# Grouped-query attention in split precision: four passes written out, and the high parts of the staged weights made by GpSimd

## The edit

The loops over the passes become four written-out passes on every engine, so `it` is a plain number throughout. For every weight behind those of the first group's start, the cast to the high part moves from VectorE to GpSimd, which does it right ahead of its own subtraction; the tables that placed the casts on VectorE fall away, and so does `weights_at`. The waits move with the casts.

```diff
-UNIT_AT = {2: (0, 1), 3: (1, 4), 4: (0, 3)}
-WO_AT = {1: (0, 0), 5: (7,), 6: (6,)}
@@ on every engine (sp, pool, act, dve, pe)
-            with pe.Fori(0, PASSES - 1) as it:
-                one_pass(it, False)
-            one_pass(PASSES - 1, True)
+            for it in range(PASSES):
+                one_pass(it, it == PASSES - 1)
@@ GpSimd
             def split_unit(it, gl, u):
 
                 n = it * (UNITS * PAIR) + UNITS * gl + u
+                if not (isinstance(it, int) and it == 0 and gl == 0):
+                    pool.wait_ge(projected, job_index(it, gl - 1, 1, u) + 1)
+                    pool.wait_ge(stage_loaded[u % 2], stage_count(it * PAIR + gl, u))
+                    pool.tensor_copy(w_hi[:, u], unit_stage(u)).then_inc(w_hi_done, 1)
                 pool.wait_ge(w_hi_done, n + 1)
                 pool.tensor_tensor(w_lo[:, u], unit_stage(u), w_hi[:, u].bitcast(F32),
                                    ALU.subtract).then_inc(w_split, 1)
 
             def split_wo(it, gl, h):
                 n = it * (R * PAIR) + R * gl + h
+                if h >= 2 and not (isinstance(it, int) and it == 0 and gl == 0):
+                    pool.wait_ge(out_projected, it * STEPS + gl * NT)
+                pool.wait_ge(wo_split, n)
+                pool.wait_ge(stage_loaded[h % 2], stage_count(it * PAIR + gl, UNITS + h))
+                pool.tensor_copy(wo_hi[:, wo_slot(gl, h), :], stage[:, h % 2, :]).then_inc(wo_hi_done, 1)
                 pool.wait_ge(wo_hi_done, n + 1)
                 s = wo_slot(gl, h)
                 pool.tensor_tensor(wo_lo[:, s, :], stage[:, h % 2, :],
@@ VectorE
-            def weights_at(it, ls, place, in_final):
-
-                gl, i = divmod(ls, NT)
-                for n, u in enumerate(SPLIT_UNITS.get(i, ()) if not in_final else ()):
-                    if place == UNIT_AT[i + 1][n]:
-
-                        dve.wait_ge(projected, job_index(it, gl, 1, u) + 1)
-                        unit_hi(it, gl + 1, u)
-                for n, (dg, h) in enumerate(SPLIT_WO.get(i, ())):
-                    if place == WO_AT[i + 1][n] and not (in_final and dg):
-
-                        if not (isinstance(it, int) and it == 0 and ls == 0):
-                            dve.wait_ge(out_projected, it * STEPS + ls)
-                        rows_hi(it, gl + dg, h)
-
@@ in softmax_at of VectorE
-                        weights_at(it, ls, place, in_final)
-
```

More of the change, by code:

```diff
@@ L406, in one_pass @@
                         load_wo(it * PAIR + gl + 1, h)
-            with sp.Fori(0, PASSES - 1) as it:
-                one_pass(it, False)
-            one_pass(PASSES - 1, True)
+            for it in range(PASSES):
+                one_pass(it, it == PASSES - 1)
             for i in range(NT):
@@ L511, in one_pass @@
                             rope(it, *job, cos=staged(it, *job))
-            with pool.Fori(0, PASSES - 1) as it:
-                one_pass(it, False)
-            one_pass(PASSES - 1, True)
+            for it in range(PASSES):
+                one_pass(it, it == PASSES - 1)
         @block.scalar
@@ L686, in one_pass @@
                     softmax_at(n + 3)
-            with act.Fori(0, PASSES - 1) as it:
-                one_pass(it, False)
-            one_pass(PASSES - 1, True)
+            for it in range(PASSES):
+                one_pass(it, it == PASSES - 1)
         @block.vector
@@ L957, in one_pass @@
                     softmax_at(n + 2)
-            with dve.Fori(0, PASSES - 1) as it:
-                one_pass(it, False)
-            one_pass(PASSES - 1, True)
+            for it in range(PASSES):
+                one_pass(it, it == PASSES - 1)
         @block.tensor
```

## The computation

```python
xn = _layernorm(x, axis=-1)
q = hidden_states @ Wq + bq        # hidden_states is xn here
k = hidden_states @ Wk + bk
v = hidden_states @ Wv + bv
q = _rope(q, pos); k = _rope(k, pos)
scores = jnp.einsum('bgrsd,bgtd->bgrst', qg, k) / jnp.sqrt(jnp.float32(D))
scores = jnp.where(causal[None, None, None], scores, jnp.finfo(scores.dtype).min)
probs = jax.nn.softmax(scores, axis=-1)
ctx = jnp.einsum('bgrst,bgtd->bgrsd', probs, v)
return ctx @ Wo + bo
# the routed term
low = jnp.einsum('bsd,hrd->bshr', x, A)
out = jnp.einsum('bshr,hor,bsh->bso', low, B, scores)   # scores = H * softmax(router logits)
x = x + _L0_attn_ref(xn, ...) + _L0_ffn_ref(xn, ...)
```

## Where the time went without the edit

| what | value |
|---|---|
| median time | 1069.55 us |
| profiled execution, time / span | 1073.73 us / 1071.9 us |
| TensorE busy (matmul) | 1025.9 us, 96% |
| ScalarE busy | 728.4 us, 68% |
| VectorE busy | 689.3 us, 64% |
| GpSimd busy | 562.2 us, 52% |
| granted TensorE clock, mean | 0.992 |
| DMA, mean | 26 GB/s |

### One profiled run, no edit

The page is one execution under the profiler, slowest core; times in us unless marked ns, Lnnn a source line. Parts: engine busy times, 40 slices in busy tenths (PEclk is TensorE's granted clock), DMA queues, the critical chain, the costliest instruction groups (busy, mean ns, idle before and its releaser), DMA issues.

```text
span 1071.9 us, 16817 instructions
## 1 busy us (share of the span) xinstructions
PE 1025.9 (96%) x5272; PEld 850.4 (79%) x5272; DVE 689.3 (64%) x1406; ACT 728.4 (68%) x1375; POOL 562.2 (52%) x450
## 2 busy tenths in 40 slices
PE   6799999999998999999998999999999999999997
PEld 5668888788887888878887888878888888887875
DVE  6957756576655766466654766657666576756664
ACT  3447777676866667676874767767776776767764
POOL 2878373673636725386444846367364772637000
PEclk9899999999999999999999999999999999999999
DMA  5110100010000110011000010001000010000000
GB/s 188 40 40 21 40 20 1 20 41 30 12 2 22 40 30 11 1 40 40 11 10 18 25 40 20 2 20 40 20 21 1 30 31 30 11 1 21 20 20 20
DMA packets 33677, 28.21 MB, mean 26 GB/s; under 512 B 1840, under 2 KB 26928, under 8 KB 33584
## 3 DMA queue, kind: packets, MB, share of 16 engines
q1 hardware_dynamic: 32336, 25.43, 8.0%
q10 hardware_dynamic: 1248, 1.62, 0.4%
HBM read 24.95 MB, written 2.10 MB: 25 GB/s over the span
## 4 chain that ended last, share of the span: by engine, by line
PE 85%; DVE 7%; ACT 4%; issue 3%; DMA 0%; DVEq 0%; ACTq 0%
PE turn L1141 11%; PE proj L999 7%; PE proj L1001 7%; PE proj L1000 7%; PE ctx L1171 6%; PE score L1027 6%; PE ctx L1175 6%; PE ctx L971 6%; PE ctx L1173 6%; PE score L1029 6%; PE score L1028 6%; PE ctx L972 5%; PE ctx L973 5%; ACT probs_odd L556 1%; DVE ctx_lo L696 1%
## 5 line engine op out<-in xcount | busy, mean ns | idle before, releaser
L696 DVE TENSOR_TENSOR pT_lo<-turn,pT_hi 128x512 fp32r<-128x512 f32 x288 | 194.9, 687 | 153.0 <-ACT pT_hi L655 152.3
L655 ACT ACTIVATE pT_hi<-turn 128x512 fp32r<-128x512 f32 x288 | 165.1, 594 | 101.7 <-PE turn L1141 101.1
L718 DVE TENSOR_REDUCE neg_max<-score 128x1 f32<-128x128 f32 (+7 forms) x256 | 194.0, 758 | 8.7
L999 PE MATMUL proj<-xT_hi,w_hi 128*128 128x512 f32 x372 | 150.5, 405 | 3.5 <-DVE xT_lo L696 1.9
L1001 PE MATMUL proj<-xT_hi,w_lo 128*128 128x512 f32 x372 | 147.4, 396 | 0.0
L1000 PE MATMUL proj<-xT_lo,w_hi 128*128 128x512 f32 x372 | 147.1, 395 | 0.0
L1027 PE MATMUL score<-kT_hi,qT_hi 128*128 128x512 f32 (+2 forms) x384 | 137.2, 357 | 9.8 <-ACT probs_odd L556 7.6
L431 POOL TENSOR_TENSOR wo_lo<-stage,wo_hi 128x512 fp32r<-128x512 f32 x30 | 39.1, 1312 | 190.0 <-DVE wo_hi L734 190.0
L1171 PE MATMUL ctx<-pT_hi,v_hi 128*128 128x512 f32 x288 | 130.5, 453 | 3.4 <-DVE pT_lo L696 2.6
L1029 PE MATMUL score<-kT_hi,qT_lo 128*128 128x512 f32 (+2 forms) x384 | 131.7, 343 | 0.0
L1028 PE MATMUL score<-kT_lo,qT_hi 128*128 128x512 f32 (+2 forms) x384 | 131.2, 342 | 0.0
(11 more groups left out here) (99 smaller groups left out, 2108.5 us busy)
## 6 DMA issues: line engine op xcount, KB each, us to landing
stage<-wq SPq DMA_DIRECT2D x32, 256.0 KB, 2.8
stage<-wo SPq DMA_DIRECT2D x32, 256.0 KB, 2.6
acc<-x SPq DMA_DIRECT2D x4, 512.0 KB, 6.4
stage<-wk SPq DMA_DIRECT2D x8, 256.0 KB, 2.7
stage<-wv SPq DMA_DIRECT2D x8, 256.0 KB, 2.9
out<-acc SPq DMA_DIRECT2D x8, 256.0 KB, 2.0
cos_sb<-cos_t ACTq DMA_DIRECT2D x1, 512.0 KB, 5.4
sin_sb<-sin_t ACTq DMA_DIRECT2D x1, 512.0 KB, 6.2
```

What stands on the lines that cost most here:

```text
L696: return dve.tensor_tensor(out_lo, src_ps, hi.bitcast(F32), ALU.subtract)
L718: dve.tensor_reduce(neg_max[:, h:h + 1], o, AX.X, ALU.max, negate=True).then_inc(max_done, 1)
L999: pe.matmul(o[:, :], w_hi[:, unit, k, :], xT_hi[:, k, cols], start=(k == 0), stop=False)
```

## A guess before measuring

TensorE, busy 96% of the span, was taken to bound the kernel. Loop returns -8, step 0 casts -5.5, low parts elsewhere -1.5 and later rotary embeddings +1 sum to -14 us, giving 1055.5 us, range 1046 to 1064.

## Measured

Run time went down by 1.3%.

The changed kernel takes 1057.07 us (median of 4 runs, 1057.00 to 1057.59) against 1070.42 us for the kernel before (median of 4, 1068.68 to 1071.34, a fourth run added to the three above): 13.35 us less, a ratio of 0.9873 with a 95% interval of 0.9853 to 0.9892. The forecast was 1055.5 us with a range of 1046 to 1064.

The account below looks back on a forecast made before the run.

Parts of the forecast that it names:

- Each return of the loop costs 3.8 us: At the loop's two returns: 2.1 us of standstill plus 1.7 us at a low clock each, 7.6 us, taken as 8.
- late softmax work: Entering the restarted step after a loop return with it may add a little, so 7.6 us is taken as 8.
- The two casts in step 0 hold up the exponentials and the context's low part, 5.5 us: Step 0 of each group: without VectorE's two casts TensorE waits less, 8 groups at 0.7 us, about 5.5 us saved.
- Less delay of the low parts elsewhere, 1.5 us: Outside step 0's casts: low parts of the turned blocks are delayed less, which may save 1.5 us.
- GpSimd has room for the casts, at a price of 1 us: GpSimd takes some 72 casts, at most about 90 us; later rotary embeddings in steps 1 to 3 may cost 1 us.
- The rival, that GpSimd fills up and ScalarE stands still for its buffers: Short steps: ScalarE waits for rotary buffers, TensorE loses 3 us in each of 8 groups, about 1080 us; slower given 0.04.

## Review

### Why the prediction was right, and where a step of it was wrong

The change made the kernel 13.35 us faster (1070.42 to 1057.07 us) where 14 us were forecast. The total was met by luck in part: the loop's returns were priced rightly, but a term of 5.5 us was not there and others made up for it. The main cause is the loop: with the passes written out and every cast left on VectorE, the median fell from 1071.78 to 1063.86 us, and in the profiled runs the stretch from the first step's output to the last one's fell from 989.67 to 979.63 us, 10.0 of the 14.4 us that the whole change takes off it. The rest comes from the six casts of projection weights per group in steps 1 to 3: with them alone put back on VectorE in the changed kernel the stretch grew from 975.31 to 979.82 us.

**"Each return of the loop costs 3.8 us": right.** The prediction took 2.1 us of standstill and 1.7 us for a stretch at a granted clock of 0.57 behind it, twice, 7.6 us, raised to 8 for late softmax work. The two steps behind a return fell from 14.50 and 14.62 us to 10.65 and 10.62, together 7.85 us. These lines of the kernel before show the standstill and the slow matmuls behind it (the loop's end, TensorE):

```profile
321.26 0.39 PE L1000 MATMUL proj<-xT_lo,w_hi 128*128 128x512 f32 x1
...
321.49 0.39 PE L1001 MATMUL proj<-xT_hi,w_lo 128*128 128x512 f32 x1
...
323.92 0.67 PE L1141 MATMUL turn<-ident,probs_even 128*128 128x128 f32 x4 [2.04 <-issue]
...
324.74 0.63 PE L1000 MATMUL proj<-xT_lo,w_hi 128*128 128x512 f32 x1
325.17 0.63 PE L1001 MATMUL proj<-xT_hi,w_lo 128*128 128x512 f32 x1
```

Matmuls of 512 columns start 0.23 us apart at 321 us and 0.43 us apart at 325 us: the granted clock of 324 to 328 us was 0.57, near the lower of its two levels (1.2 of 2.4 GHz), after 2 us without work. With no standstill there is no such stretch: the same place after the change runs at 1.00. Around this return, the queues that bring instructions were at work (DMA of the kernel before, 318 to 326 us):

```profile
DMA packets 6, 0.07 MB, mean 8 GB/s; under 512 B 0, under 2 KB 0, under 8 KB 0
...
q8 instruction: 2, 0.03, 1.6%
q14 instruction: 4, 0.03, 1.4%
```

Six packets in 8 us, and six again in the 8 us around the second return (574 to 582 us), against 93 in 1072 us over the whole span; after the change the whole count is 74, and the same place (309 to 325 us) has none. The Trainium skill, "Runtime: NRT & Kernel Launch", section "Instruction fetch mechanics", says that a taken branch to a place outside of the instructions at hand forces a fetch before the engine can go on. The packets agree with that rule; that the fetch is what the 2.04 us wait for was not isolated.

**What the loop cost besides: missed.** The prediction saw only the returns. The loop cost another 2.2 us net. In step 1 of every second group it cost 0.92 us each (38.98 to 36.23 us for three), of which steps 2 and 3 gave 1.7 us back; 1.25 us more lay in steps 4 and 7, about 0.1 us in each, and their cause was not read. In that step 1 a cast of VectorE started 0.52 us behind the instruction before it instead of 0.08, began just as GpSimd took up its next instruction, and took 1.55 us instead of 0.63; the context's low part came late behind it, and TensorE waited 0.64 us for that. What delays its start inside the loop shows in the profile only as "issue"; that it is the work on waits that hold a loop counter was not shown.

**"The two casts in step 0 hold up the exponentials and the context's low part, 5.5 us": wrong, it is nothing.** The step took a neighbour in time for a cause. With the casts of the output weights alone put back on VectorE the stretch took 975.01 us against 975.31, and TensorE's wait for the exponentials is 7.6 us in 8 waits before and after the change. Its wait for the context's low part did fall, from 8.3 us in 9 waits to 6.4 in 6, but it fell as far with only the passes written out. The two casts took 0.75 us from 198.63 us on, in the kernel before; the low part of the context, which needs the high part that ScalarE writes, started in that kernel as soon as this was there:

```profile
198.66 0.60 ACT L670 ACTIVATE ctx_hi<-ctx 128x512 fp32r<-128x512 f32 x1 [0.29 <-PE ctx L1175]
...
199.30 0.69 DVE L696 TENSOR_TENSOR ctx_lo<-ctx,ctx_hi 128x512 fp32r<-128x512 f32 x1
```

The casts filled idle time; after the change VectorE sits idle there instead:

```profile
195.91 0.69 DVE L700 TENSOR_TENSOR ctx_lo<-ctx,ctx_hi 128x512 fp32r<-128x512 f32 x1 [0.57 <-ACT ctx_hi L675]
```

The wait for the exponentials goes back to ScalarE's own order, which the change doesn't touch. After the change, the row maximum that the exponential needs is done at 197.27 us, but ScalarE works for the rotary embedding until 197.64:

```profile
196.36 1.28 ACT L554 ACTIVATE rot<-straight 64x512 f32<-64x512 f32 x2
...
196.85 0.42 DVE L722 TENSOR_REDUCE neg_max<-score 128x1 f32<-128x256 f32 x1
...
197.67 0.47 ACT L561 ACTIVATE probs_odd<-score,neg_max 128x256 f32<-128x256 f32 x1
...
198.29 0.38 PE L1013 MATMUL score<-kT_hi,qT_hi 128*128 128x256 f32 x1 [0.94 <-ACT probs_odd L561]
```

**"Less delay of the low parts elsewhere, 1.5 us": the mechanism was right and the size wrong, 4.3 to 4.5 us.** With the casts of the projection weights alone put back on VectorE, the first cast of step 2 in each of seven groups stood ahead of the low part of a turned block, TensorE waited 0.53 us for that in the group looked at, and each step 2 took 0.6 us longer; over the whole kernel that wait rose from 1.2 us in 8 waits to 5.0 us in 15. The reason why a cast of 0.42 us of work does this was not in the prediction: VectorE's casts and copies from SBUF to SBUF are held by an instruction that GpSimd is running. At the same places of the changed kernel, 42 extra maxima of 0.40 us each cost nothing (975.15 us), and 42 extra copies, 0.42 us where GpSimd is idle and up to 1.42 us beside it, cost 4.1 us (979.44), nearly as much as the casts. Being held is not enough to cost time: five of the six casts or copies of a group lengthened no step, some of them though held to 1.0 or 1.2 us. The trace of before had a hint: the casts `w_hi<-stage` ran from 410 to 1566 ns with one shape. The Trainium skill, "SBUF — State Buffer", section "Who interferes with whom", states that a VectorE copy or cast in a 2-port mode and GpSimd take turns on a pair of ports that they share, each for its whole instruction, and that a reduction never contends. The traces agree: in the kernel before and in those with the passes alone written out, with the projection casts put back and with the extra copies, every cast of projection weights and every extra copy that began while GpSimd ran an instruction ended 0.27 to 0.30 us after that instruction, and the maxima kept to 398 to 410 ns, though 35 of the 42 overlapped one.

**"GpSimd has room for the casts, at a price of 1 us": the room was right, the price of 1 us cannot be seen.** Its 72 casts took 44.2 us, half of the 90 that were allowed for them, as a cast takes 0.61 us and a subtraction 1.3. In step 0 of group 1 they start as soon as the output before is done (191.08 us), and the last low part is ready at 195.17 us, well before the output's first matmul at 198.74 us. In the kernel before, GpSimd stood idle for 8.62 us there and the last low part was ready at 201.75 us. The rival, that GpSimd fills up and ScalarE stands still for its buffers, did not come about: no step 0 to 2 is longer after the change. Step 3 is 0.80 us longer in total (103.42 to 104.22), and is so with the passes written out alone (104.23 us), so the move is not its cause.

The sum held by luck, because errors cancelled: 5.5 us expected of step 0 were not there and the loop's returns gave 0.15 us less than 8, while the casts in steps 1 to 3 gave 2.8 us more than the 1.5 expected (4.3), the loop 2.2 us more besides its returns, and the 1 us of GpSimd was not paid.

### What to carry to other kernels

Count a loop's return as the standstill of the engine that bounds the kernel plus the stretch at a lower clock behind it, here 2.0 us of standstill and 1.8 to 2.0 us behind it a time (3.85 and 4.00 us), and write the passes out where there are few of them. Before a wait is put down to the instruction that stands ahead in time, look at when that instruction's successor had its own input ready: the casts in step 0 ended just as the low part could start, and without them nothing was sooner. Where an instruction on VectorE shows a wide spread of durations at one shape, look at what GpSimd runs at that moment; a cast or copy from SBUF that is short alone may be better off on GpSimd itself, even if it takes longer there (0.61 us against 0.42). Look first at whether the engine that bounds the kernel waits for what stands behind it: here, with the passes written out, one cast of projection weights in six was worth moving.

### What the runs showed of the hardware that was not expected

- A cast or copy of VectorE of 128x512 float32 in SBUF takes 0.42 us with GpSimd idle; beside an instruction of GpSimd of 1.29 us it takes up to 1.57 us and ends 0.27 to 0.30 us after it. A maximum over 128x256 from SBUF takes 0.40 us in either case.
- A cast of 128x512 takes GpSimd 0.61 us, half of its 1.3 us for a subtraction or product of that size.
- At one place inside the loop a cast with waits ahead of it started 0.52 us behind the start of its forerunner, written out 0.08 us; it then met GpSimd's next instruction, and the step took 0.92 us longer.
